# The low-part subtractions of an attention loop all on GpSimd, and its maxima taken two banks at a time on VectorE

**Trace summary.** How to read it: one execution, slowest core, us unless ns; L and a number is a source line. 1 busy time by engine, 2 the same in 40 slices (tenths; PEclk the granted TensorE clock), 3 DMA queues, 4 the chain that set the end, 5 groups by cost and what they waited for, 6 DMA issues and landing times. The chain is left out here.

```text
span 3101.9 us, 85331 instructions
## 1 busy us (share of the span) xinstructions
PE 2558.2 (82%) x33785; PEld 1693.5 (55%) x33785; DVE 2254.3 (73%) x3443; ACT 1342.5 (43%) x1627; POOL 1506.9 (49%) x800
## 2 busy tenths in 40 slices
PE   3479887888788978888788879887888888968996
PEld 2245554555455645555455545554556555656885
DVE  8567776778677767787677767776777777446874
ACT  4134443444344434444444434443444344525662
POOL 2035554656455546565465545554655565811001
PEclk9789999999999999999999999999999999988998
DMA  2441213121312131112202131213121300050000
GB/s 96 112 122 36 66 56 82 36 66 36 102 38 64 36 103 37 51 50 61 77 31 71 49 89 36 66 56 82 36 66 36 95 2 2 2 147 18 2 2 10
DMA packets 98563, 172.21 MB, mean 56 GB/s; under 512 B 10280, under 2 KB 87664, under 8 KB 92656
## 3 DMA queue, kind: packets, MB, share of 16 engines
q1 hardware_dynamic: 94864, 162.46, 18.3%
q10 hardware_dynamic: 3296, 4.10, 0.4%
HBM read 100.72 MB, written 65.81 MB: 54 GB/s over the span
## 5 line engine op out<-in xcount | busy, mean ns | idle before, releaser
L527 POOL TENSOR_TENSOR att_prob_low<-att_prob 128x1024 f16<-128x1024 f32 x704 | 1454.3, 2067 | 1188.2 <-ACT att_prob L734 1156.1
L797 DVE TENSOR_REDUCE att_part<-all_banks 128x1 f32<-128x512 f32 (+1 forms) x1920 | 1228.7, 666 | 602.5 <-PE all_banks L568 592.0
L734 ACT ACTIVATE att_prob<-all_banks 128x1024 f32<-128x1024 f32 x960 | 968.4, 1009 | 1251.0 <-PE all_banks L593 1203.4
L568 PE MATMUL all_banks<-att_kc,att_qc 128*128 128x512 f16 (+1 forms) x1920 | 726.2, 382 | 421.6 <-DVE att_part L797 343.2
L592 PE MATMUL all_banks<-att_qc,att_kc 128*128 128x512 f16 (+1 forms) x1888 | 722.0, 382 | 0.7 <-issue 0.7
L593 PE MATMUL all_banks<-att_qd,att_kd 128*128 128x512 f16 (+1 forms) x1888 | 721.9, 382 | 0.0
L810 DVE TENSOR_TENSOR att_prob_low<-att_prob 128x1024 f16<-128x1024 f32 (+1 forms) x256 | 612.2, 2392 | 34.5 <-ACT att_prob L734 28.7
L608 PEld LDWEIGHTS all_banks<-att_v,att_prob 128*128 128x128 bf16 x7552 | 541.7, 99 | 125.8 <-ACT att_prob L734 11.1
L608 PE MATMUL all_banks<-att_v,att_prob 128*128 128x65 f16 x7552 | 597.4, 193 | 3.7 <-ACT att_prob L734 3.7
L610 PE MATMUL all_banks<-att_v,att_prob 128*128 128x64 f16 x7552 | 599.1, 195 | 0.9 <-issue 0.9
L610 PEld LDWEIGHTS all_banks<-att_v,att_prob 128*128 128x128 bf16 x7552 | 508.8, 98 | 103.1 <-issue 1.5
(11 more groups left out here) (274 smaller groups left out, 2152.8 us busy)
## 6 DMA issues: line engine op xcount, KB each, us to landing
att_v<-v_all SPq DMA_DIRECT2D x16, 1870.5 KB
att_kc<-k_high SPq DMA_DIRECT2D x32, 928.5 KB, 10.8
v_all<-att_stage_v SPq DMA_DIRECT2D x112, 258.0 KB, 2.5
att_kd<-k_low SPq DMA_DIRECT2D x16, 928.5 KB, 15.5
k_high<-att_stage_h SPq DMA_DIRECT2D x98, 128.0 KB, 1.7
k_low<-att_stage_l SPq DMA_DIRECT2D x98, 128.0 KB, 1.9
prep_ctx<-in_ctx SPq DMA_DIRECT2D x5, 640.0 KB, 11.8
later_ctx<-in_ctx SPq DMA_DIRECT2D x1, 3200.0 KB
```

Source lines behind the costliest of these rows:

```text
L527: pool.tensor_tensor(prob_low[g % NL][:, :], p, p.bitcast(BF16)[:, 1:4 * BANK:2], op=ALU.subtract).then_inc(split_pool, 1)
L568: pe.matmul(X[n % 2][:, 0:kwidth(c)], qc[:, e, j * P:(j + 1) * P], kc[:, e, c * BANK:c * BANK + kwidth(c)], start=True, stop=True).then_in ...
L734: act.activation(o, i, ACT.Exp, scale=SCALE).then_inc(exp_done, 1)
L797: dve.tensor_reduce(part[:, j, c:c + 1], X[n % 2][:, 0:kwidth(c)], axis=AX.X, op=ALU.max)\
```

**Timings so far.**

| what | value |
|---|---|
| median of 3 runs | 3104.51 us (3103.67 to 3106.13) |
| profiled execution | 3103.7 us, span 3101.9 us |
| granted TensorE clock, mean | 0.962 |
| TensorE matmuls (PE) | 2558.2 us busy, 82% |
| TensorE weight loads (PEld) | 1693.5 us, 55% |
| VectorE (DVE) | 2254.3 us, 73% |
| GpSimd (POOL) | 1506.9 us, 49% |
| ScalarE (ACT) | 1342.5 us, 43% |

**Reference program.**

```python
x = layer_norm(x, ln_m_g, ln_m_b)           # 6404 rows of context
lat = layer_norm(latents, ln_l_g, ln_l_b)   # 1024 tokens
q = lat @ Wq
kv = jnp.concatenate([x, lat], axis=1) @ Wkv
...
dots = jnp.einsum('bhid,bhjd->bhij', q, k) * scale
attn = jax.nn.softmax(dots, axis=-1)
out = jnp.einsum('bhij,bhjd->bhid', attn, v)
```

**Change tried.** All 60 subtractions of a head are now on GpSimd, counted by one semaphore; before, VectorE had those with g % 4 == 1 and the short units. Both max matmuls of a unit stand directly behind each other on TensorE, ahead of the low part and the side task. VectorE reads both banks in one reduction, with two results, unless one of the two slots is the narrow last chunk of keys. VectorE does a side task's subtraction ahead of the maxima and no longer between them. The constants of the semaphores change with this, not shown.

```diff
@@ -394,19 +394,6 @@
 
         def full_tiles(n):
             return sum(t < FULL_TILES for t in vtiles(n))
-
-        def by_pool(g):
-            return g % 4 != 1 and g % SIDE != PAIRS
-
-        POOL_SPLITS = sum(by_pool(g) for g in range(UNITS))
-        DVE_SPLITS = UNITS - POOL_SPLITS
-
-        def wait_split(eng, b, g):
-
-            if by_pool(g):
-                eng.wait_ge(split_pool, POOL0 + b * POOL_SPLITS + sum(by_pool(x) for x in range(g + 1)))
-            else:
-                eng.wait_ge(split_dve, SPLIT0 + b * DVE_SPLITS + sum(not by_pool(x) for x in range(g + 1)))
 
         def slots_at(b, e, g):
 
...
@@ -512,7 +499,7 @@
         def _(pool):
             pool.memset(kd[DH:P, :, :], 1.0 / DH).then_inc(filled, 1)
             pool.wait_ge(filled, 1)
-            pool.memset(spare[:, 0:1], 0.0).then_inc(split_pool, POOL0)
+            pool.memset(spare[:, 0:1], 0.0).then_inc(low_split, SPLIT0)
             for r in range(NR):
                 pool.memset(stage_v[r][:, :, :, :], 1.0).then_inc(filled, 1)
             pool.wait_ge(filled, 3)
...
@@ -520,12 +507,16 @@
 
             def head(b):
                 for g in range(UNITS):
-                    if by_pool(g):
-                        pool.wait_ge(exp_done, EXP0 + b * UNITS + g + 1)
-                        pool.wait_ge(low_done, LOW0 + b * UNITS + g - 2)
-                        p = prob[g % NP][:, :]
-                        pool.tensor_tensor(prob_low[g % NL][:, :], p, p.bitcast(BF16)[:, 1:4 * BANK:2],
-                                           op=ALU.subtract).then_inc(split_pool, 1)
+                    pool.wait_ge(exp_done, EXP0 + b * UNITS + g + 1)
+                    pool.wait_ge(low_done, LOW0 + b * UNITS + g - 2)
+                    if g % SIDE == 0:
+                        pool.wait_ge(low_split, SPLIT0 + b * UNITS + g)
+                    n, w = (TAIL, BANK) if g % SIDE == PAIRS else (P, 2 * BANK)
+                    p = prob[g % NP][0:n, :]
+                    if g % SIDE == PAIRS:
+                        pool.wait_ge(low_split, SPLIT0 + b * UNITS + g)
+                    pool.tensor_tensor(prob_low[g % NL][0:n, 0:w], p[:, 0:w], p.bitcast(BF16)[:, 1:2 * w:2],
+                                       op=ALU.subtract).then_inc(low_split, 1)
 
             with pool.Fori(0, HEADS) as b:
                 head(b)
...
@@ -612,7 +603,7 @@
                 last.then_inc(high_done, 1)
 
             def apply_low(b, e, g):
-                wait_split(pe, b, g)
+                pe.wait_ge(low_split, SPLIT0 + b * UNITS + g + 1)
                 for i, t in tiles(g):
                     for q in range(4):
                         w = prob_low[g % NL][:, i * BANK + q * P:i * BANK + (q + 1) * P]
...
@@ -656,11 +647,10 @@
                         apply_high(b, e, g, i)
                     if slots:
                         max_slot(m, me, n, i if m is b else i + e)
+                        max_slot(m, me, n + 1, i if m is b else i + e)
                     if p >= 2:
                         apply_low(b, e, g - 2)
                     side_task(b, e, g, with_max, projecting, i)
-                    if slots:
-                        max_slot(m, me, n + 1, i if m is b else i + e)
                     next_score(b, e, g, with_max)
                     if p == 0:
                         apply_high(b, e, g, i)
...
@@ -726,7 +716,7 @@
             def exp(b, g):
                 act.wait_ge(scored, b * UNITS + g + 1)
                 act.wait_ge(high_done, HIGH0 + b * UNITS + g - 2)
-                wait_split(act, *((b, g - 3) if g >= 3 else (b - 1, g - 3 + UNITS)))
+                act.wait_ge(low_split, SPLIT0 + b * UNITS + g - 2)
                 if g % SIDE == PAIRS:
                     o, i = prob[g % NP][0:TAIL, 0:BANK], S[g % 2][0:TAIL, 0:BANK]
                 else:
...
@@ -797,19 +787,20 @@
                 dve.tensor_reduce(part[:, j, c:c + 1], X[n % 2][:, 0:kwidth(c)], axis=AX.X, op=ALU.max)\
                    .then_inc(max_taken, 1)
 
+            def take_two(m, n):
+
+                if K_CHUNKS - 1 in (n % K_CHUNKS, (n + 1) % K_CHUNKS):
+                    take(m, n)
+                    take(m, n + 1)
+                else:
+                    dve.wait_ge(max_scored, m * SLOTS + n + 2)
+                    both = part[:, :, :].rearrange("p j c -> p (j c)")[:, n:n + 2]
+                    dve.tensor_reduce(both, pers.banks[:, 4:6, :], axis=AX.X, op=ALU.max).then_inc(max_taken, 2)
+
             def finish_max(m, half):
                 dve.wait_ge(max_taken, 2 + m * SLOTS + (half + 1) * (SLOTS // 2))
                 dve.tensor_reduce(top[:, 4 * half:4 * half + 4], part[:, 4 * half:4 * half + 4, :], axis=AX.X, op=ALU.max)\
                    .then_inc(top_ready, 1)
-
-            def split(b, g):
-                dve.wait_ge(exp_done, EXP0 + b * UNITS + g + 1)
-                dve.wait_ge(low_done, LOW0 + b * UNITS + g - 2)
-                n, w = (TAIL, BANK) if g % SIDE == PAIRS else (P, 2 * BANK)
-                p = prob[g % NP][0:n, 0:w]
-                dve.tensor_tensor(prob_low[g % NL][0:n, 0:w], p,
-                                  prob[g % NP][0:n, :].bitcast(BF16)[:, 1:2 * w:2], op=ALU.subtract)\
-                   .then_inc(split_dve, 1)
 
             def normalize_half(b, h):
                 dve.wait_ge(low_done, LOW0 + b * UNITS + (h + 1) * SIDE)
...
@@ -824,15 +815,11 @@
                 for g in range(UNITS):
                     m, _, n = slots_at(b, e, g)
                     slots = with_max or m is b
-                    if slots:
-                        take(m, n)
                     t = task_at(e, g - 1) if projecting and g else None
                     if t is not None:
                         split_task(i + 1, t)
-                    if not by_pool(g):
-                        split(b, g)
                     if slots:
-                        take(m, n + 1)
+                        take_two(m, n)
                         if n + 2 in (SLOTS // 2, SLOTS):
                             finish_max(m, 0 if n + 2 < SLOTS else 1)
                     if g % SIDE == PAIRS:
...
@@ -841,7 +828,6 @@
             dve.memset(zeros[:, :], 0.0).then_inc(constants, 1)
             dve.memset(spare[:, 1:2], 0.0).then_inc(normalized, NORM0)
             dve.memset(spare[:, 2:3], 0.0).then_inc(max_taken, 2)
-            dve.memset(spare[:, 3:4], 0.0).then_inc(split_dve, SPLIT0)
             for r in range(NR):
                 dve.memset(spare[:, 4 + r:5 + r], 0.0).then_inc(kq_out[r], OUT0)
                 dve.memset(spare[:, 6 + r:7 + r], 0.0).then_inc(v_out[r], OUT0)
```

More of the change, by code:

```diff
@@ L347, in stage_attention @@
         O = pers.banks[:, 7, 0:4 * (DH + 1)]
-        names = ("y_ready y_copied y_split constants filled scored exp_done split_dve split_pool high_done low_done "
+        names = ("y_ready y_copied y_split constants filled scored exp_done low_split high_done low_done "
                  "max_scored max_taken top_ready top_spread top_placed inverted normalized").split()
         s = {n: sc.sem(n) for n in names}
-        (y_ready, y_copied, y_split, constants, filled, scored, exp_done, split_dve, split_pool, high_done, low_done,
+        (y_ready, y_copied, y_split, constants, filled, scored, exp_done, low_split, high_done, low_done,
          max_scored, max_taken, top_ready, top_spread, top_placed, inverted, normalized) = (s[n] for n in names)
@@ L360, in stage_attention @@
         FIRST_L = [prob[n // 2][:, :].bitcast(F16)[:, (n % 2 * 2 + 1) * BANK:(n % 2 * 2 + 2) * BANK] for n in range(NF)]
-        EXP0, HIGH0, LOW0, SPLIT0, POOL0, NORM0, OUT0 = 2, 3, 3, 2, 1, 1, 32
+        EXP0, HIGH0, LOW0, SPLIT0, NORM0, OUT0 = 2, 3, 3, 3, 1, 32
         SIDE = PAIRS + 1
```

**Outcome.** The kernel now needs 11.5% less time.

The kernel after the change takes 2746.95 us (median of 4, 2744.41 to 2747.41), against 3104.64 us before (median of 4). The ratio is 0.8846, 95% interval [0.8831, 0.8861]: 358 us, 11.5%, less. The profiled execution took 2746.99 us, its span is 2745.2 us, and the mean granted TensorE clock is 0.962, as before.

What follows compares the result with a forecast made beforehand. TensorE, and every fourth unit what VectorE owes it, was taken to bound the attention loop. 3104.5 - 343 + 30 + 15 + 15 = 2822 us, taken as 2805 us for longer sequencer waits; range 2740 to 2890.

Steps and rivals of the forecast that it cites:

- Where the wait was: Attention loop: every fourth unit the next max matmul waits for its bank behind VectorE's subtraction; 251 waits, 343.2 us.
- Why the subtraction was dear: VectorE's subtraction was put at 2.83 us; taking 256 of them off VectorE should save nearly all of 343.2 us.
- just fits: VectorE's unit after: one two-bank reduction, at most 1.33 us, plus some 0.4 us and 0.22 us, against TensorE's 2.04 us.
- GpSimd as the new tight engine: GpSimd with all subtractions: mean 2.067 us before, then 1.89 us plus 0.15 us between two, 2.04 us a unit.
- 15 us for 36 units: Last head, units where TensorE has no maxima left: GpSimd sets the pace, about 15 us lost.
- 17 us more: Step from 2822 to 2805 us, because waits seen by TensorE's sequencer are somewhat longer than its idle rows.
- 30 us over: Small waits remaining or coming back at the max matmuls and at short units still using two reductions, about 30 us.
- The 15 us for half boundaries: At half boundaries TensorE waits for the last subtraction, another 15 us lost.
- The way to the other side: GpSimd stays slowed by VectorE's work at 2.61 us a subtraction, kernel ends near 3260 us; chance of slower 0.04.

**Why the prediction was right, and where it was not.**

**The outcome and its main cause.** I forecast a faster kernel at 2805 us, within 2740 to 2890; it takes 2747 us, a saving of 358 us. The main cause is that VectorE's subtractions no longer run into those of GpSimd, behind which they stood still while TensorE's next maxima waited for VectorE. In the kernel before, a full subtraction on VectorE took 2605 ns on average, and the typical one, begun 0.15 us after one of GpSimd, 2.83 us. Where nothing met it, it took 1.22 us. With only GpSimd's subtractions cut to 64 of 1024 columns, 293 of the 358 us came back. With the subtraction of VectorE moved ahead of the unit's first reduction in its program, and nothing else changed, it fell into a time in which GpSimd was idle (8 of 224 began beside one of GpSimd, where 222 had before); it took 1252 ns on average, and the kernel took 2745.4 us (0.8848 of before, [0.8833, 0.8862]), as fast as with the whole change (0.8846, [0.8831, 0.8861]). The wait of TensorE's weight loads for VectorE ahead of the max matmuls went from 358.2 us in the loop to 5.4 us in that kernel and to 4.5 us in the changed one.

**Where the wait was: right.** The prediction said that TensorE bounds the loop and that every fourth unit the maxima stand behind VectorE's subtraction, so that the next max matmul waits for its bank. The waits show it, before and after. Only the count was loose: I read 251 waits and 343.2 us of TensorE's idle time as the loop's, but 35 of them, 22.8 us, lie ahead of the loop, where no subtraction runs, and stayed (22.9 us after).

**Why the subtraction was dear: missed.** I took the 2.83 us as the subtraction's own length, and held its removal from VectorE to be what saves. It was in the rows that two subtractions were stretched at the same time, 2.83 us on VectorE and 2.61 us on GpSimd; I noted the slow GpSimd ones and drew nothing from it for VectorE. When VectorE's subtraction covered 64 of 1024 columns it still took 1592 ns on average, and the kernel 2884.5 us; when instead GpSimd's covered only 64, VectorE's full one took 1225 ns and the kernel 2809.0 us. So about 293 us were paid for the meeting (3102.0 us for the kernel before in the same runs), and about 60 us for 1.2 us of work standing between two reductions, where the weight loads still waited 75.2 us for VectorE. That division is read from one run of one kernel, in which GpSimd was also relieved. The Trainium skill, SBUF — State Buffer, section "SBUF: two separate sides", says that a VectorE operation with two SBUF inputs and a GpSimd operation that reads SBUF hold a shared pair of ports one at a time, for a whole instruction, and the other one blocks. The trace agrees: 1.74 us of standing until GpSimd's end and then 1.09 us. The Trainium skill, VectorE: DVE Perf Modes, section on the TRN2 errata, has (N + 151) / 0.96 ns for a 32-bit addition of two tensors, an estimate of 1.22 us for 1024 columns. The undisturbed subtractions here, with one of the two inputs in 16 bits, took 1.22 us too.

**Which part of the change saves: missed.** I argued as if both parts were needed, the merged reduction so that the unit "just fits". With the subtractions on GpSimd and the maxima as before, the kernel took 2737.6 us (0.8827, [0.8812, 0.8841]). With only the maxima changed it took 2784.3 us (0.8981, [0.8966, 0.8996]), because VectorE's subtraction came to stand ahead of the reduction and took 1254 ns. Either part, or a mere change of order, ends the meeting; the gains do not add. A merged reduction takes 1.22 us, and three single ones in a row took 1.87 us, so merging saves VectorE nothing to speak of.

**GpSimd as the new tight engine: mis-sized.** I put 1.89 us and 0.15 us between two, 2.04 us a unit, as much as TensorE. Back to back they came every 1.85 us (29 in 53.76 us). With each of GpSimd's subtractions in the changed kernel cut into two pieces, at 2.00 us a unit, the kernel took 2756.9 us, 10 us more and not 140 us. In the last half head, without maxima, GpSimd does set the pace: from one VectorE reciprocal to the next, 47.96 us before and 55.12 us after, a loss of 7 us over 30 units. I had put 15 us for 36 units; at the measured rate, by my estimate, they cost 9 us.

**The sum, term by term.** The forecast took 343.2 us of TensorE's idle rows, gave 17 us more because its weight loads see longer waits, and left 30 us over: 330 us net. The weight loads' waits for VectorE fell by 354 us in the loop (358.2 to 4.5 us): 24 us more. The 15 us for half boundaries did not come, as all of the 5.5 us that the weight loads of the low parts wait for GpSimd lie in the last half of the last head; and the units without maxima cost some 9 us and not 15 us. 24 + 15 + 6 makes 45 us of the 58 us by which the forecast was high. In the same loop the weight loads' waits that the trace puts down to no engine fell as well, from 103.7 to 88.7 us, which the forecast had no term for; why they fell stays open.

**The way to the other side did not come.** It said that GpSimd stays at 2.61 us beside VectorE's work, and the kernel ends near 3260 us. In the changed kernel its full subtraction took 1895 ns on average though VectorE was busy with reductions of PSUM and with the side tasks' subtractions, which read one operand from PSUM and one from SBUF.

**What to carry to other kernels.**

When the same operation on VectorE and on GpSimd shows two or more durations, lay the two engines' timelines over each other before taking any of them as its cost: if one begins inside the other and ends behind it by no more than its own shortest duration, it stood still, and the operation may be half as dear as its row says. Then try the order first. Moving one VectorE subtraction ahead of a reduction that it doesn't depend on gave the whole 11.5%, without giving its work to another engine. And when a change has two parts, either of which may end the same wait, run each part alone before crediting either.

**What the runs showed of the hardware that I had not expected.**

- A VectorE subtraction with both inputs in SBUF and one of GpSimd run one after the other, whichever began first running to its end. An operation of 64 columns on VectorE, begun 0.15 us after one of GpSimd, took 1.83 us that way; the one in that kernel that met none took 0.22 us. GpSimd's own, issued behind VectorE's, showed 2.61 us where it else took 1.89 us.
- VectorE's reductions from PSUM did not meet GpSimd: 684 ns for 512 columns in the kernel before, with GpSimd's subtractions of 1024 columns beside them, 685 ns in the one where these had 64.
- GpSimd's subtractions of 1024 columns show 1.89 us each, yet come every 1.85 us back to back. The Trainium skill, GPSIMD Engine Reference, section "Instruction dispatch", says that each of its cores begins its share of the next instruction when it is done with its own. By that rule two neighbours overlap a little, and the trace agrees, by 0.04 us.
